# Seven pairs' attention scores from fp32r high and low parts, and another order in the opening, on eight cores

## The chip, the cores and the metric

The kernel runs on all eight cores of one Trainium2 chip. Each core works on two of the sixteen sequences; nothing passes between the cores. The metric is the device time of the slowest core, in microseconds.

## What is computed

A macaron block over x of shape 16 x 512 x 128: half a mixture-of-experts FFN, attention, half a mixture-of-experts FFN, each behind a layernorm and each added to its input.

```python
x = x + 0.5 * ffn(layernorm(x))      # 8 experts, the best 2 of each token
x = x + attn(layernorm(x))           # 16 heads of 64, rotary on half of each head, causal
x = x + 0.5 * ffn(layernorm(x))
# in attn
scores = einsum('bhqd,bhkd->bhqk', Q, K); scores = where(causal, -inf, scores) / 8
out = einsum('bhqk,bhkd->bhqd', softmax(scores), V)
# in ffn: h = x @ Wi[e], o = h @ Wo[e], weighted by softmax(x @ Wr) of the chosen experts
```

All of it is in 32-bit floats. Where the kernel needs a product nearly as exact as fp32 at a lower price it splits both sides in an fp32r high part and an fp32r low part and sums three products: high by high, high by low, low by high.

## The kernel before

A core has two sequences (b = 0, 1) of 512 tokens, in four tiles of 128. The 16 heads go in eight pairs, so there are 16 iterations of one loop, which the text numbers 0 to 15; the two heads of a pair have 64 dimensions each and lie in partitions 0 to 63 and 64 to 127. Every engine runs its own list, written out by hand, with semaphores between them.

**One iteration p on TensorE** (`body`, in this order): scores of unit 0 (query tile 3 against 512 keys), transposes of the last pair's unit 2 probabilities, projection of Q of pair p + 2, scores of unit 1 (query tile 2 against 384 keys and tile 0 against 128), projection of K of pair p + 2, the last pair's weighting of the values, transposes of unit 0, the spreading of the denominators (`spread_den`), scores of unit 2 (query tile 1 against 256 keys), transposes of unit 1, and between them what the tables `EXTRAS` and `FIRST_EXTRAS` put there (values, output projection, router, experts, Y1 for the next sequence's FFN and Y2 for the last one's). Before each unit of scores it waits until ScalarE has copied the transposes that held the PSUM bank.

**Scores** (`scores`, L571): for each query tile two fp32 matmuls, one for each head, with a stationary side of 64 x 128 and a moving side of 64 x 128, 256, 384 or 512. Both come from `rot`, which holds three pairs. The first unit waits for `qk_sum`, which GpSimd raises when it has added the two rotary terms.

**VectorE in one iteration**: the maxima of unit 0 (`maxima`, L1200, a subtraction with a row maximum that also leaves PSUM), a norm or gate stage where `VECTOR` has one, rotary terms of Q for pair p + 2 (`rotate`, L1157 and L1158), maxima of unit 1, rotary terms of K, maxima of unit 2, the multiplication by the reciprocal denominators (`normalise`, L1225), then extras and `invert` (L1210 and L1213), which makes the denominators' reciprocals and spreads them 64 wide. **ScalarE**: copies of the transposes (L839), exponentials of unit 0, of unit 1, copy, exponentials of unit 2 (L827). **GpSimd**: for every `rotate` one multiplication (L1388) and one addition (L1394).

**The opening FFN** (`prologue`). TensorE runs dummy matmuls on zeros (`keep_warm`, L423), the norm's transposes, the router, then multiplies the experts' factors Wi and Wo together (`products`, L668): experts 0 to 3, five dummy matmuls in between, experts 4 to 7. ScalarE writes the high part of each half (L795) and VectorE the low part (L1280). `edge_experts` follows: eight units (token tile t, half c of the experts), each three fp32r matmuls (L415, L416, L418), each of which waits for the low part of its half. VectorE takes half 0 straight into X (`edge_mix`, L1141), ScalarE half 1 into `Z_edge` with the gates (`edge_gate`, L788), GpSimd adds pairs of three tiles of them (`edge_pairs`, L1428), and TensorE sums what is left with an identity (`edge_sum`, L496), after which VectorE adds it to X (`edge_add`, L1124). Next are the norm of the attention, its transposes, and pair 0.

Of the kernel before, what the change touches and what calls it, by code (L numbers as in the profile page):

```python
# [5 lines left out]
F32 = mybir.dt.float32  # L6
# [6 lines left out]
P = 128  # L13
# [10 lines left out]
QT = S // P  # L24
# [20 lines left out]
WARM_FACTORS = (2, 5)  # L45
# [6 lines left out]


# [149 lines left out]
def build(nc, x, w_qkv, w_o, w_r, w_i, w_out, cos_q, sin_q, cos_k, sin_k, ident_d, rank_d, mask_d, out):  # L203
    outer = ExitStack()
    with outer:
# [23 lines left out]
        with ExitStack() as st:  # L229
# [3 lines left out]
            def asem(name):  # L233
# [45 lines left out]
            zeros = asb("zeros", [P, S], F32R)  # L279

# [57 lines left out]
                asem(n) for n in ("pv_ready", "inv_done", "wide_done", "o_done"))  # L338
            O_BANK = 7
# [61 lines left out]
            with nc.Block() as block:  # L401

                @block.tensor
                def _(pe):
# [80 lines left out]
                    def edge_sum(edge, t0):  # L485

                        for n in range(2):
                            left = HALF // 2 if t0 + n < PAIRED[edge] else HALF
# [3 lines left out]
                            for e in range(left):  # L492
                                if t0 + n >= PAIRED[edge]:

                                    pe.wait_ge(edge_read_act, edge_gated(edge, t0 + n, e if n else HALF - 1))
                                mm = pe.matmul(edge_sums(t0)[:, n, :], ident[:, :], Z_edge[:, t0 + n, e],  # L496
                                               start=(e == 0), stop=(e == left - 1), skip_group_check=True)
# [51 lines left out]
                    def scores(b, p, u):  # L549
# [18 lines left out]
                        for i in UNITS[u]:  # L568
                            at, n, q = SCORE_AT[i], (i + 1) * P, slice(i * P, (i + 1) * P)
                            for a in range(2):  # L570
                                mm = pe.matmul(unit_bank(pair, u, a)[:, at:at + n], rot[OWN[a], r, 0, q], rot[OWN[a], r, 2, 0:n],  # L571
                                               start=(i == UNITS[u][0]), stop=(i == UNITS[u][-1]), skip_group_check=True)
                                if i == UNITS[u][-1]:
                                    mm.then_inc(scores_ready, 1)
# [180 lines left out]
                def _(act):  # L755
# [74 lines left out]

                    def copy_pt(b, sh, p, u, heads=(0, 1)):
# [60 lines left out]
                    def body(b, first, last):  # L892
                        for p in range(NPAIR):
# [7 lines left out]
                            exps(b, p, 0)  # L901
                            if first and p == 1:
# [256 lines left out]

# [444 lines left out]
```

## Time and profile before

| | us |
|---|---|
| median of 3 runs (lowest, highest) | 247.98 (247.94, 248.69) |
| profiled execution, its time | 247.42 |
| its span on the slowest core, core 2 | 245.6 |
| busy TensorE, share of the span | 236.1, 96% |
| busy VectorE | 182.9, 74% |
| busy ScalarE | 158.6, 65% |
| busy GpSimd | 120.7, 49% |

The spans of the eight cores lie between 244.5 and 245.6 us. A row of a timeline has the start, the duration and the count of a run of like instructions, and in brackets the idle time ahead of it with what ended it; a matmul's recorded duration overlaps the next one's, so that prices of TensorE are taken from start to start. A row of busy time by stretch has the stretch, its length, then the busy time and count of TensorE, PEld (the load of the stationary side), VectorE, ScalarE and GpSimd, the granted clock as a share of 2.4 GHz, and two columns on DMA. Inputs are all read by about 20 us.

### The profile page before, as it was taken

To read this page: it belongs to the slowest core of one execution; us is meant where nothing else is said; L and a number is where in the kernel's file an instruction comes from. 1 tells how busy PE (TensorE), PEld (TensorE's weight loads), DVE (VectorE), ACT (ScalarE), POOL (GpSimd) and SP (SyncE) were. 2 spreads that over 40 slices of the span, in tenths; PEclk is the share of its full clock that TensorE was granted. 3 is DMA by queue.
4 is the path that set the end of the run, shared out by engine and by line. 5 is a ranking of instruction groups with operands and counts; after the bars stand their busy time and mean duration, and the time that the engine had idled before them with its cause. 6 is when DMAs were issued, how large, how long until landed. Compare 5 with 4: busy or idle time off the path is not lost.

```text
span 245.6 us, 4477 instructions; the slowest of 8 cores (244.5 to 245.6 us)
## 1 busy us (share of the span) xinstructions
PE 236.1 (96%) x1432; PEld 157.4 (64%) x1432; DVE 182.9 (74%) x622; ACT 158.6 (65%) x488; POOL 120.7 (49%) x116
## 2 busy tenths in 40 slices
PE   7998999989999999999999999989999999999995
PEld 6776655565656657556765665655757655766864
DVE  3777899979897767977766559678585994744794
ACT  2266348586757564767668776777867578584573
POOL 3024848982848489646180707263725260404534
PEclk9999999979999999999999999999999999999999
DMA  5991000000000000000000000000000000000011
GB/s 123 292 313 72 0 1 0 3 0 1 3 0 1 0 3 1 1 3 0 0 3 0 1 3 1 0 0 3 0 4 0 0 3 0 1 0 4 0 32 53
DMA packets 4342, 5.69 MB, mean 23 GB/s; under 512 B 608, under 2 KB 2912, under 8 KB 4192
## 3 DMA queue, kind: packets, MB, share of 16 engines
q1 hardware_dynamic: 3616, 5.18, 6.9%
q10 hardware_dynamic: 704, 0.24, 0.4%
q8 instruction: 11, 0.18, 0.3%
q14 instruction: 11, 0.09, 0.1%
HBM read 4.89 MB, written 0.52 MB: 22 GB/s over the span
## 4 chain that ended last, share of the span: by engine, by line
PE 66%; DVE 14%; ACT 12%; issue 4%; POOL 3%; DVEq 0%; POOLq 0%
PE banks L571 13%; PE banks L585 12%; PE banks L608 10%; PE banks L641 6%; ACT probs L827 6%; DVE probs L1200 4%; PE banks L415 4%; PE banks L418 3%; PE banks L416 3%; PE banks L423 3%; ACT probsT L839 2%; PE banks L542 2%; PE banks L621 2%; DVE rot L1158 2%; DVE rot L1157 2%
## 5 line engine op out<-in xcount | busy, mean ns | idle before, releaser
L827 ACT ACTIVATE probs<-probs,negmax 128x512 f32<-128x512 f32 (+3 forms) x128 | 70.5, 554 | 23.6 <-DVE negmax L1200 23.5
L1200 DVE CUSTOM_DVE_ANT_0 probs<-banks,causal 128x512 f32<-128x512 f32 (+3 forms) x128 | 55.9, 483 | 24.6 <-PE banks L571 24.6
L839 ACT ACTIVATE probsT<-banks 128x512 f32<-128x512 f32 (+3 forms) x128 | 48.7, 434 | 29.4 <-PE banks L585 29.2
L1388 POOL TENSOR_TENSOR rot<-rot,tables 128x512 f32<-128x512 f32 x30 | 38.6, 1286 | 58.6 <-DVE rot L1158 56.4
L585 PEld LDWEIGHTS banks<-ident,probs 128*128 128x128 f32 x320 | 35.4, 142 | 30.0 <-issue 17.5
L571 PE MATMUL banks<-rot 64*128 64x512 f32 (+3 forms) x256 | 47.3, 468 | 3.0 <-ACT probsT L839 2.9
L585 PE MATMUL banks<-ident,probs 128*128 128x128 f32 x320 | 47.1, 282 | 0.1
L1394 POOL TENSOR_TENSOR rot<-rot 128x512 f32<-128x512 f32 x30 | 38.9, 1296 | 2.4
L608 PE MATMUL banks<-probsT,V 128*64 128x128 f32 (+3 forms) x256 | 38.2, 439 | 0.0
L571 PEld LDWEIGHTS banks<-rot 64*128 64x128 f32 x256 | 20.9, 186 | 20.0 <-ACT probsT L839 9.9
L827 ACT ACTIVATION_READ_ACCUMULATOR probs<-probs,negmax 128x1 f32 x128 | 24.4, 191 | 0.0
L608 PEld LDWEIGHTS banks<-probsT,V 128*64 128x64 f32 x256 | 15.8, 136 | 13.2 <-issue 10.6
L1408 POOL TENSOR_TENSOR Z<-Z 128x512 f32<-128x512 f32 x8 | 10.2, 1274 | 24.5 <-DVE Z L1114 24.3
L1158 DVE STREAM_SHUFFLE rot<-banks 128x512 f32<-128x512 f32 x30 | 22.0, 735 | 0.0
L1157 DVE TENSOR_TENSOR rot<-banks,tables 128x512 f32<-128x512 f32 x30 | 20.5, 683 | 0.0
L423 PE MATMUL banks<-zeros 128*128 128x512 f32 x48 | 15.3, 446 | 1.3 <-POOL zeros L1458 1.3
L542 PE MATMUL banks<-xT_hi,W_hi 128*128 128x512 f32 x32 | 15.3, 479 | 0.5 <-ACT xT_hi L768 0.3
L641 PEld LDWEIGHTS banks<-WoT,OT 128*128 128x128 f32 x128 | 15.1, 192 | 1.0 <-issue 0.8
L641 PE MATMUL banks<-WoT,OT 128*128 128x128 f32 x128 | 15.7, 276 | 0.0
L546 PE MATMUL banks<-xT_lo,W_hi 128*128 128x512 f32 x32 | 12.9, 403 | 0.3 <-DVE xT_lo L1034 0.3
L415 PE MATMUL banks<-M_hi,xT_hi 128*128 128x512 f32 x30 | 13.0, 435 | 0.1
L817 ACT ACTIVATE V<-banks 128x512 f32<-128x512 f32 x16 | 9.5, 600 | 5.0 <-PE banks L418 4.9
(108 smaller groups left out, 342.0 us busy)
## 6 DMA issues: line engine op xcount, KB each, us to landing
wn<-in_L_attn_W_qkv_dram SPq DMA_DIRECT2D x1, 1024.0 KB, 10.5
probsT<-in_L_ffn_Wi_dram SPq DMA_DIRECT2D x2, 256.0 KB, 5.3
probsT<-in_L_ffn_Wo_dram SPq DMA_DIRECT2D x2, 256.0 KB, 7.1
wn<-in_L_attn_W_qkv_dram SPq DMA_DIRECT2D x1, 512.0 KB, 11.0
WoT<-in_L_attn_W_o_dram SPq DMA_DIRECT2D x1, 512.0 KB, 11.2
tables<-in_cos_q_dram SPq DMA_DIRECT2D x1, 256.0 KB, 9.3
tables<-in_sin_q_dram SPq DMA_DIRECT2D x1, 256.0 KB, 9.2
tables<-in_cos_k_dram SPq DMA_DIRECT2D x1, 256.0 KB, 8.7
```

The source lines that it names most:

```text
L415: pe.matmul(o, l_hi, r_hi, start=True, stop=False)
L571: mm = pe.matmul(unit_bank(pair, u, a)[:, at:at + n], rot[OWN[a], r, 0, q], rot[OWN[a], r, 2, 0:n], start=(i == UNITS[u][0]), stop=(i == U ...
L585: mm = pe.transpose(unit_bank(pair, u, a)[:, to:to + P], probs[:, a, at:at + P], ident[:, :])
L608: mm = pe.matmul(banks[a * DK:(a + 1) * DK, O_BANK, j * P:S], V[:, j, hd * DK:(hd + 1) * DK], probsT[:, a, j, j * P:S], start=(j == QT - 1 ...
L641: mm = pe.matmul(o[:, i * P:(i + 1) * P], OT[:, p, i * P:(i + 1) * P], WoT[:, p, :], start=(p == pairs[0] and (i == 0 or last and i == QT ...
L827: ex = act.activation(probs[:, a, cols], probs[:, a, cols], ACT.Exp, scale=-1.0, bias=negmax[:, a, i:i + 1], accum_out=den[:, p % 2, i, a: ...
L839: cp = act.activation(probsT[:, a, 0:i + 1, i * P:(i + 1) * P], of.rearrange("p (j c) -> p j c", c=P), ACT.Copy)
L1157: dve.tensor_tensor(rot[:, r, n, :], o, tables[:, n, :], ALU.mult)
L1158: dve.stream_shuffle(rot[:, r, n + 1, :], o, mask=swap).then_inc(shared_read_dve, 1)
L1200: mx = dve.tensor_tensor_reduce(probs[:, a, cols], unit_bank(pair, u, a)[:, at:at + (i + 1) * P], causal[:, S - (i + 1) * P:S], -1.0, 3e38 ...
L1388: pool.tensor_tensor(rot[:, r, n + 1, :], rot[:, r, n + 1, :], tables[:, n + 1, :], ALU.mult).then_inc(sin_done, 1)
L1394: pool.tensor_tensor(rot[:, r, n, :], rot[:, r, n, :], rot[:, r, n + 1, :], ALU.add).then_inc(qk_sum, 1)
```

## The change

Pairs 4, 5, 7, 8, 9, 12 and 13 (`SPLIT_PAIRS`) get their scores from parts. In iteration p - 1 ScalarE copies Q and K of the pair to fp32r (`high_qk`, behind the exponentials of unit 0, one instruction of 128 x 1024), VectorE subtracts that from Q and K (`low_qk`, ahead of the maxima of unit 2, one instruction of 128 x 1024), and in iteration p TensorE runs three fp32r matmuls for each head and query tile, in rounds of the two heads, in place of one fp32 matmul; the pair's first unit waits for the low parts. The parts have two slots, taken in turn. In the opening FFN one dummy matmul stands between the two products instead of five, `edge_experts` does unit (2, 0) ahead of (0, 1), and the second `edge_sum` takes three of tile 3's experts first, then tile 2, then tile 3's last one. In iteration 1 VectorE runs the maxima of unit 1, `rotate` of Q and `invert` in this order; it ran `invert`, `rotate` and the maxima.

```diff
-WARM_FACTORS = (2, 5)
+WARM_FACTORS = (2, 1)
+SPLIT_PAIRS = [4, 5, 7, 8, 9, 12, 13]
...
+            EDGE_ORDER = [[(0, 0), (1, 0), (2, 0), (0, 1), (1, 1), (3, 0), (2, 1), (3, 1)],
+                          [(0, 0), (1, 0), (0, 1), (1, 1), (2, 0), (3, 0), (2, 1), (3, 1)]]
+            SUM_ORDER = [[(0, 0), (0, 1), (1, 0), (1, 1)],
+                         [(1, 0), (1, 1), (1, 2), (0, 0), (0, 1), (1, 3)]]
             def edge_order(edge):
-                return [(t0 + n, c) for t0 in range(0, QT, 2) for c in range(2) for n in range(2)]
+                return EDGE_ORDER[edge]
...
-                        if u == 0:
+                        if u == 0 and pair not in SPLIT_PAIRS:
                             pe.wait_ge(qk_sum, 2 * pair + 2)
+                        elif u == 0:
+                            pe.wait_ge(parts_low, SPLIT_PAIRS.index(pair) + 1)
...
+                            hi, lo = qk_hi[:, pair % 2], qk_lo[:, pair % 2]
+                            passes = [(hi, hi), (hi, lo), (lo, hi)] if pair in SPLIT_PAIRS else [None]
+                            for n_, parts in enumerate(passes):
+                                for a in range(2):
+                                    if pair in SPLIT_PAIRS:
+                                        left, right = parts[0][OWN[a], 0, q], parts[1][OWN[a], 1, 0:n]
+                                    else:
+                                        left, right = rot[OWN[a], r, 0, q], rot[OWN[a], r, 2, 0:n]
...
+                    def high_qk(b, sh, p):
+                        act.wait_ge(qk_sum, 2 * k + 2)
+                        if k - 2 in SPLIT_PAIRS:
+                            act.wait_ge(scores_ready, unit_no(k - 2, 2, 1) + 1)
+                        act.activation(qk_hi[:, k % 2, :, :], rot[:, r, 0:3:2, :], ACT.Copy).then_inc(parts_high, 1)
...
                             exps(b, p, 0)
+                            if started and not (last and nsh):
+                                high_qk(b, nsh, pn)
...
+                    def low_qk(b, sh, p):
+                        dve.wait_ge(parts_high, SPLIT_PAIRS.index(k) + 1)
+                        dve.tensor_tensor(qk_lo[:, k % 2, :, :], rot[:, r, 0:3:2, :], qk_hi[:, k % 2, :, :].bitcast(F32),
+                                          ALU.subtract).then_inc(parts_low, 1)
...
                             if first and p == 1:
                                 full("1", b, 1)
+                                maxima(b, p, 1)
+                                rotate(b, nsh, pn, 0)
                                 invert(b, 0, 0)
-                            own(b, p, "a", first, last)
-                            if started and more:
-                                rotate(b, nsh, pn, 0)
-                            run(extras(p, "mid", first, last), b)
-                            maxima(b, p, 1)
+                            else:
+                                own(b, p, "a", first, last)
+                                if started and more:
+                                    rotate(b, nsh, pn, 0)
+                                run(extras(p, "mid", first, last), b)
+                                maxima(b, p, 1)
...
+                            if started and not (last and sh1):
+                                low_qk(b, sh1, p1)
```

## Rows read from the trace of the kernel before

**Rows 1.** The page: shares of the chain that ended last, by engine.

```profile
PE 66%; DVE 14%; ACT 12%; issue 4%; POOL 3%; DVEq 0%; POOLq 0%
```

**Rows 2.** Span and mean granted clock of core 3.

```profile
core 3: 245.4 us, clock 0.998
```

**Rows 3.** Timeline of TensorE, core 2, iteration 7: start, duration, instructions.

```profile
118.75 1.13 PE L571 MATMUL banks<-rot 64*128 64x512 f32 x4
119.81 0.66 PE L585 MATMUL banks<-ident,probs 128*128 128x128 f32 x4
...
120.54 0.40 PE L543 MATMUL banks<-xT_hi,W_lo 128*128 128x512 f32 x1
120.78 0.40 PE L546 MATMUL banks<-xT_lo,W_hi 128*128 128x512 f32 x1
121.10 1.14 PE L571 MATMUL banks<-rot 64*128 64x384 f32 x8
122.17 0.50 PE L542 MATMUL banks<-xT_hi,W_hi 128*128 128x512 f32 x1
...
125.37 1.09 PE L585 MATMUL banks<-ident,probs 128*128 128x128 f32 x8
126.29 0.60 PE L621 MATMUL banks<-ident,inv_wide 128*128 128x128 f32 x4
126.82 0.70 PE L571 MATMUL banks<-rot 64*128 64x256 f32 x4
127.46 0.50 PE L415 MATMUL banks<-W_hi,xT_hi 128*128 128x512 f32 x1
```

**Rows 4.** Line L571 from 118.85 to 118.95 us: durations in ns, starts.

```profile
L571 PEld LDWEIGHTS banks<-rot x4: 183/184/186, 118.7 to 118.9; 64*128 64x128 f32 x4
L571 PE MATMUL banks<-rot x2: 693/694/694, 118.7 to 118.8; 64*128 64x512 f32 x2
```

**Rows 5.** Timelines of VectorE and ScalarE, core 2: SBUF prices.

```profile
30.73 0.67 DVE L1180 TENSOR_TENSOR rot<-rot 128x512 f32<-128x512 f32 x1
...
19.23 3.28 ACT L878 ACTIVATE W_hi<-wn 128x512 fp32r<-128x512 f32 x6
```

**Rows 6.** Timelines of VectorE and ScalarE, core 2: idle time at the two places.

```profile
77.56 0.42 DVE L1200 CUSTOM_DVE_ANT_0 probs<-banks,causal 128x256 f32<-128x256 f32 x1 [1.42 <-PE banks L571]
...
127.56 0.42 DVE L1200 CUSTOM_DVE_ANT_0 probs<-banks,causal 128x256 f32<-128x256 f32 x1 [2.34 <-PE banks L571]
...
112.70 0.61 ACT L827 ACTIVATE probs<-probs,negmax 128x384 f32<-128x384 f32 x1 [1.01 <-DVE negmax L1200]
```

**Rows 7.** Busy time by stretch, core 2: iteration 5.

```profile
96.10:106.30 10.20, 10.20 (x67) 6.25 (x67) 9.98 (x41) 6.60 (x20) 6.67 (x8) 1.00 0.00 1
```

**Rows 8.** Timeline of TensorE, core 0, opening FFN.

```profile
10.48 1.39 PE L423 MATMUL banks<-zeros 128*128 128x512 f32 x5
11.71 1.05 PE L668 MATMUL banks<-probsT 128*128 128x128 f32 x8
12.52 0.48 PE L415 MATMUL banks<-M_hi,xT_hi 128*128 128x512 f32 x1
...
19.94 1.60 PE L496 MATMUL banks<-probsT,ident 128*128 128x128 f32 x12 [0.46 <-POOL probsT L1428]
```

**Rows 9.** Timelines of VectorE and ScalarE, core 0, opening FFN.

```profile
11.60 0.68 DVE L1280 TENSOR_TENSOR M_lo<-banks,M_hi 128x512 fp32r<-128x512 f32 x1
...
17.94 2.18 ACT L788 ACTIVATE probsT<-banks,gate 128x128 f32<-128x128 f32 x8 [0.51 <-PE banks L418]
```

**Rows 10.** Timelines of VectorE, GpSimd and TensorE, core 0, iteration 1.

```profile
45.42 1.28 DVE L1213 COPY inv_wide<-inv_den 128x512 f32<-128x512 f32 x1
...
45.13 1.29 POOL L1388 TENSOR_TENSOR rot<-rot,tables 128x512 f32<-128x512 f32 x1
...
51.26 0.70 PE L571 MATMUL banks<-rot 64*128 64x256 f32 x4 [1.01 <-ACT probsT L839]
```

**Rows 11.** Busy time by stretch, core 2, after its idle time in iteration 1.

```profile
53.00:54.00 1.00, 1.00 (x5) 0.70 (x4) 0.39 (x2) 0.68 (x5) 0.92 (x2) 0.50 0.00 0
```

More of the change, by code:

```diff
@@ L341, in build, with sum_order @@
             FIRST_ROTATED = [(0, 2), (0, 0), (1, 2), (1, 0)]
+            EDGE_ORDER = [[(0, 0), (1, 0), (2, 0), (0, 1), (1, 1), (3, 0), (2, 1), (3, 1)],
+                          [(0, 0), (1, 0), (0, 1), (1, 1), (2, 0), (3, 0), (2, 1), (3, 1)]]
+            SUM_ORDER = [[(0, 0), (0, 1), (1, 0), (1, 1)],
+                         [(1, 0), (1, 1), (1, 2), (0, 0), (0, 1), (1, 3)]]
             def edge_order(edge):
-                return [(t0 + n, c) for t0 in range(0, QT, 2) for c in range(2) for n in range(2)]
+                return EDGE_ORDER[edge]
+            def sum_order(edge, t0):
+                if edge == 0:
+                    return SUM_ORDER[t0 // 2]
+                return [(n, e) for n in range(2) for e in range(HALF // 2 if t0 + n < PAIRED[edge] else HALF)]
             def edge_count(edge, t, c):
@@ L485, in edge_sum @@
                     def edge_sum(edge, t0):
-                        for n in range(2):
-                            left = HALF // 2 if t0 + n < PAIRED[edge] else HALF
+                        units = sum_order(edge, t0)
+                        for at, (n, e) in enumerate(units):
                             if t0 + n < PAIRED[edge]:
                                 pe.wait_ge(edge_paired, edge_pairs_done(edge, t0 + n))
[L492 to L497, printed above, removed]
+                            else:
+                                pe.wait_ge(edge_read_act, edge_gated(edge, t0 + n, e if n else HALF - 1))
+                            mm = pe.matmul(edge_sums(t0)[:, n, :], ident[:, :], Z_edge[:, t0 + n, e],
+                                           start=(at == 0), stop=(at == len(units) - 1), skip_group_check=True)
                         mm.then_inc(edge_half_sum, 1)
@@ L569, in scores @@
                             at, n, q = SCORE_AT[i], (i + 1) * P, slice(i * P, (i + 1) * P)
[L570 to L574, printed above, removed]
+                            hi, lo = qk_hi[:, pair % 2], qk_lo[:, pair % 2]
[6 more added lines that the diff above has]
+                                        left, right = rot[OWN[a], r, 0, q], rot[OWN[a], r, 2, 0:n]
+                                    ends = i == UNITS[u][-1] and n_ == len(passes) - 1
+                                    mm = pe.matmul(unit_bank(pair, u, a)[:, at:at + n], left, right,
+                                                   start=(i == UNITS[u][0] and n_ == 0), stop=ends, skip_group_check=True)
+                                    if ends:
+                                        mm.then_inc(scores_ready, 1)
                     def turn_probs(b, sh, p, u, heads=(0, 1)):
@@ L1337, in body @@
                                 own(b, p, "b", first, last)
+                            sh1, p1 = after(p, 1)
+                            if started and not (last and sh1):
+                                low_qk(b, sh1, p1)
                             own(b, p, "c", first, last)
```

10 lines of the change are left out of this document (added).

## The prediction

> **What bounds the kernel now.** I read the shares of the chain first: two thirds of the chain that ended last lie on TensorE, the rest on VectorE and ScalarE in turns [rows 1]. Then I read the chain in order of time. From iteration 4 on it stays on TensorE for whole iterations: 4, 5, 7, 8, 12 and 13 nearly throughout, 9 in its second half. In 1, 3, 6 and 10 it goes from VectorE's maxima over ScalarE's exponentials and copy back to the scores of unit 2. So a cheaper score counts in the seven pairs as TensorE's own time, as long as nothing else comes late there. Next come TensorE's timeline for prices, VectorE's and ScalarE's for the idle time where the new instructions go, and the opening on core 0, which waits for no transfer there. Against the profiled execution (247.42, of which 245.6 are the span) I work with spans; 1.8 lie around the span, and the median is 0.56 above this execution.
>
> **The scores of one pair, before.** Unit 0 runs from 118.75 to 119.81, 1.06; unit 1 from 121.10 to 122.17, 1.07; unit 2 from 126.82 to 127.46, 0.64; together 2.77 [rows 3]. At 2.4 GHz four passes over 512 columns are 0.85, over 384 + 128 again 0.85, over 256 columns 0.43. All three units are 0.2 longer than that, as if each had a fixed 0.2 for its first load and for the change of array shape. And these sums hold for both heads at once: two matmuls and their loads start together, 128 x 512 each, and the second pair of loads begins at 118.9 while the first pair of matmuls, of the same partitions, still runs [rows 4].
>
> **The same, after.** Three rounds of both heads. An fp32r matmul of 512 columns is followed by the next after 0.24 [rows 3]; I take 0.23 for a round. Unit 0: 0.2 + 3 x 0.23 = 0.89, a gain of 0.17. With few columns the load binds: eight transposes of 128 columns run at 0.92 for eight, 0.115 each [rows 3], although 128 columns are only 0.053 of streaming. So a round of 128 takes 0.115, of 256 about 0.12, of 384 about 0.17. Unit 1: 0.2 + 3 x 0.17 + 3 x 0.115 = 1.06, no gain. Unit 2: 0.2 + 3 x 0.12 = 0.56, a gain of 0.08. That is 0.25 a pair. The other end is streaming alone, 3/4 of 2.13, a gain of 0.53. The row nearest to the unknown (loads of 64 partitions, pairwise at once) is the transposes' one, but it is of full height; I take 0.35. Pair 9 is bound by VectorE in its first half and pair 5 sits in an iteration where VectorE is busy 9.98 of 10.20 [rows 7], so I count 6.5 pairs: **2.3**, from 1.6 (6.5 x 0.25) to 3.5 (6.5 x 0.53).
>
> At this place a rule speaks against the change. The pair of loads at 118.9 did overlap the running matmuls of its own partitions [rows 4]. The Trainium skill, "TensorE: Matmul & The Clock Gate", Part 3, The mechanism, says that loads overlap running matmuls only when the row group differs; by it every round would show its load. The price, from the transposes' row: fp32 has two load rounds for a tile and the split three, so one more load of 0.115 would be bare in each of four tiles, 0.46 a pair, which takes the whole gain of 0.35 and more. The trace disagrees with it for fp32; for fp32r in half height nothing here shows it, and so it is a rival below.
>
> **What the parts cost.** ScalarE's copy: six of 512 columns take 3.28, 0.547 each, so 1.1 at most for 1,024 [rows 5]. It stands where ScalarE waits for VectorE's maxima, 1.01 in iteration 6 [rows 6] and about 1.0 in the other six. In iterations 3 and 6 the chain goes through just these exponentials, so up to 0.1 each shows. Queued behind it: the exponentials of unit 1 and the copies which free banks for the scores of unit 2. VectorE's subtraction: 0.67 for 512 columns [rows 5], so 1.2 to 1.35. It stands ahead of the maxima of unit 2, where VectorE is idle for 1.42 in iteration 3 and 2.34 in iteration 7 [rows 6]; both hide it, but with little left in 3 and 6. Queued behind it: those maxima, then `normalise`. No extra wait shows: the rotary sums of GpSimd for pair p + 1 were queued in iteration p - 1, and in the tightest case (pair 7, in iteration 5) they end some 4 us before ScalarE reaches its copy. GpSimd itself gets nothing. I count 0.15 lost, from 0 to 1.0 if the cover is gone in half of the seven iterations.
>
> **The opening.** Five dummies stand from 10.48 to 11.71 on core 0 [rows 8], 0.25 each. One instead of five brings the second product forward by 0.9, to 10.8. But the experts' first unit, 0.8 behind it, needs the low part of half 0, which VectorE works on from 11.60 to 12.2 [rows 9], so it starts at 12.27 and not at 12.52 [rows 8]: 0.25. Unit (2, 0) fills the wait for half 1, 0.18. ScalarE waited 0.51 for unit (2, 1) and began at 17.94 [rows 9]; it begins at 17.5, and now (0, 1) is one unit later, which ScalarE only just absorbs: 0.45. The last sum started at 19.94 because GpSimd's pair of tile 2 came late [rows 8], and then did its 12 records in 1.6. Taking three of tile 3's experts first leaves three matmuls behind ScalarE's last gate, so it ends some 0.6 sooner. What is late next is the norm, VectorE and GpSimd, all of it released by this sum. Sum 1.05 on core 0; on core 2 the second product waits for its factors anyway, leaving 0.55. The slowest core decides: **0.8**, from 0.5 to 1.1.
>
> **Iteration 1.** TensorE stood still for 1.01 before the scores of unit 2 [rows 10], because ScalarE's exponentials of unit 1 came late behind `invert` and `rotate` on VectorE. `invert`'s copy took 1.28 [rows 10], where its other instances take 0.43: GpSimd's multiplication ran from 45.13 to 46.42 [rows 10], and the copy ended behind it. With the maxima first the exponentials start 2.2 sooner. But `invert` now meets the multiplication that `rotate` of Q releases, at about 48.4; its copy ends at about 50.0, and `spread_den`, due at 49.65, waits 0.4 for it. So the scores of unit 2 start at 50.55, and not at 51.26: **0.7**, from 0 to 1.0. Moved `rotate` costs the sums of pair 3 some 0.2, with 20 us to spare. What is late next is the logits' copy, which moves with the exponentials of unit 2.
>
> **The slowest core.** After that idle time core 2 ran at half the clock (1.2 GHz) from 53 to 56 [rows 11]; other cores did not. With a shorter stall I expect it not to, and then core 3 with 245.4 [rows 2] is the one to start from, not 245.6.
>
> **The sum.** 245.4 - 2.3 + 0.15 - 0.8 - 0.7 = 241.75. With 1.8 around the span 243.55, and with 0.56 between this execution and the median **244.1**.
>
> **The rivals.** First, *loads show, or the parts' cover is gone*: the scores gain nothing, and 244.1 + 2.15 = 246.3. For it speaks that the narrow rounds are bound by loads already; against it the overlap of loads in [rows 4]. Chance 0.15. Second, *streaming alone counts*, 0.53 a pair: 3.5 for 2.3, so 242.9, and with both orders at their upper ends 242.3. Chance 0.12. Third, *the clock falls in the opening*: with four dummies fewer TensorE is idle for some 0.85 from 10.0 and for 0.6 from 11.6, and a like gap cost core 2 its clock in iteration 1. Three us at half rate would cost about 1.5, so 245.6; against it, seven cores kept their clock over a gap of 1.0. Chance 0.07. Fourth, the other side: *the two heads' fp32r matmuls run one after another*. Then a round is two matmuls: unit 0 0.2 + 6 x 0.23 = 1.58, unit 1 0.2 + 6 x 0.17 + 6 x 0.115 = 1.91, unit 2 0.2 + 6 x 0.12 = 0.92, in all 4.41 for 2.77, a loss of 1.64 in each of seven pairs and 11.5 in all: 244.1 + 2.3 + 11.5 = 257.9. The point from which it decides: the change loses once a round of unit 0 takes over 0.33. Against it: fp32 heads do run together; for it: nothing shows fp32r in half height. Chance 0.08. A last way, that the fp32r passes run as fp32 ones do, is ruled out by the 0.24 of [rows 3].
>
> **How the numbers follow.** The forecast has 0.58, and a range of its own from 243.2 to 245.2. 242.2 to 246.7 holds it and the first three rivals (0.92), less their tails. A measurement here can tell about 0.3% (0.7 us) from no change. Faster by more than that: all cases but the fourth rival and a fourth of the first, 0.88; within it 0.04; slower 0.08.
>
> **What would show the steps.** In pairs 4, 7, 8, 12 and 13 the start-to-start times of the units: 0.89, 1.06 and 0.56, two heads' records starting together. Bare loads would show as rounds of 0.3 in unit 0; serial heads as rounds of 0.46. VectorE's subtraction at 1.2 to 1.35 with idle time left before the maxima of unit 2, ScalarE's copy at 1.1 with its exponentials of unit 1 at most 0.1 later. The experts' eight units without a gap, the last sum ending about 1.1 sooner on core 0. In iteration 1 a gap of 0.4 before `spread_den` for 1.01 before the scores, and no core at half clock. The forecast is wrong if a round costs other than I take it, or if VectorE's iterations 5 and 9 swallow what the pairs give.

## The result, and the profile after

The changed kernel takes **244.85 us** (median of 4 runs, 244.55 to 245.18), the kernel before 248.13 in the same session (247.94 to 248.69): a ratio of 0.9878, 95% interval [0.9843, 0.9913]. The forecast was 244.1. One execution of all (262.39, of the kernel `low part 5 behind the gates` further down) had two cores at a lower clock and is left out of its median. The profiled execution took 245.01, of which 243.2 are the span of core 6, the slowest; the eight spans lie between 241.7 and 243.2. No core lost its clock: core 2 of before, at half clock for 3 us [rows 11], has no such stretch now.

The page: busy time, and shares of the chain that ended last (before: [rows 1]).

```profile
PE 232.6 (96%) x1484; PEld 160.7 (66%) x1484; DVE 195.0 (80%) x629; ACT 165.7 (68%) x495; POOL 127.0 (52%) x116
...
PE 61%; DVE 17%; ACT 13%; issue 4%; POOL 4%; DVEq 0%; POOLq 0%; ACTq 0%
```

TensorE's share of the chain fell by 5 points and VectorE's rose by 3. TensorE is still busy for 96% of the span: the win is shorter work, not filled gaps.

The next fence is TensorE's timeline after, core 0, the three units of pair 4 (line L598). Set it against [rows 3], which is the same form of unit before.

```profile
81.44 0.50 PE L598 MATMUL banks<-qk_hi 64*128 64x512 f32 x2
81.77 0.40 PE L598 MATMUL banks<-qk_lo,qk_hi 64*128 64x512 f32 x2
82.01 0.40 PE L598 MATMUL banks<-qk_hi,qk_lo 64*128 64x512 f32 x2
82.34 0.65 PE L612 MATMUL banks<-ident,probs 128*128 128x128 f32 x4
...
84.32 0.44 PE L598 MATMUL banks<-qk_hi 64*128 64x384 f32 x2
84.60 0.33 PE L598 MATMUL banks<-qk_lo,qk_hi 64*128 64x384 f32 x2
84.77 0.34 PE L598 MATMUL banks<-qk_hi,qk_lo 64*128 64x384 f32 x2
84.95 0.22 PE L598 MATMUL banks<-qk_hi 64*128 64x128 f32 x2
85.01 0.27 PE L598 MATMUL banks<-qk_lo,qk_hi 64*128 64x128 f32 x2
85.12 0.27 PE L598 MATMUL banks<-qk_hi,qk_lo 64*128 64x128 f32 x2
...
90.17 0.39 PE L598 MATMUL banks<-qk_hi 64*128 64x256 f32 x2
90.39 0.28 PE L598 MATMUL banks<-qk_lo,qk_hi 64*128 64x256 f32 x2
90.51 0.28 PE L598 MATMUL banks<-qk_hi,qk_lo 64*128 64x256 f32 x2
90.72 0.51 PE L432 MATMUL banks<-M_hi,xT_hi 128*128 128x512 f32 x1
```

Read the starts. Unit 0 takes 82.34 - 81.44 = 0.90 instead of 1.06 (forecast 0.89), unit 2 takes 0.55 instead of 0.64 (0.56). Unit 1 is followed by an idle moment here; where work follows at once, on core 6 from 97.80 to 98.81, it takes 1.01 instead of 1.07 (1.06). A pair takes 2.46 for 2.77, 0.31 less; the forecast took 0.35. From start to start a round of both heads that follows another costs 0.24 at 512 columns, 0.17 to 0.18 at 384, 0.12 at 256 and 0.06 to 0.11 at 128. The first and the last round of a unit are up to 0.1 longer (0.33 each in unit 0), which is the fixed part of the unit. The two matmuls of a record start within 0.01 us of each other: the heads run together. And the load of the second round's stationary side lies inside the first round's matmuls, which run from 81.44 to 81.94 on the same partitions (PEld, core 0 after):

```profile
81.55 0.19 PEld L598 LDWEIGHTS banks<-qk_lo,qk_hi 64*128 64x128 f32 x2
```

**Where the time went on one core.** This table is worked out from TensorE's timelines on core 0: from one pair's first score to the next pair's, and the stretch before the first.

| core 0 | first score | it. 0 | 1 | 2 | 3 | 4 | 5 | 6 | 7 | 8 | 9 | 10 | 11 | 12 | 13 | 14 |
|---|---|---|---|---|---|---|---|---|---|---|---|---|---|---|---|---|
| before | 32.67 | 9.12 | 13.47 | 12.76 | 13.81 | 13.67 | 10.21 | 12.45 | 11.87 | 13.67 | 11.92 | 10.93 | 11.50 | 12.36 | 10.43 | 10.95 |
| after | 31.92 | 9.11 | 13.06 | **13.52** | 13.83 | 13.54 | 9.90 | 12.49 | 11.57 | 13.37 | 11.68 | 10.92 | 11.52 | 12.06 | 10.13 | 10.94 |

The opening gave 0.75. The seven split pairs gave 0.13 + 0.31 + 0.30 + 0.30 + 0.24 + 0.30 + 0.30 = 1.88, and iteration 6, where the parts of pair 7 are made, took 0.04. Iteration 1 gave 0.41. And iteration 2, which the change does not touch, grew by **0.76**. What follows the first score of pair 15 is 33.0 in both. Together 2.2, the difference of core 0's two spans, 244.8 and 242.6.

Why iteration 2 grew is seen on VectorE and GpSimd. Core 0 after: VectorE's routing ranks (for each token, the place of each expert among the eight), then GpSimd's instructions of the same time.

```profile
52.65 0.18 DVE L1083 TENSOR_REDUCE top<-logit 128x4 f32<-128x32 f32 x1 [0.29 <-ACT logit L799]
52.75 1.41 DVE L1086 TENSOR_TENSOR ge<-logit 128x256 f32<-128x256 f32 x1
54.08 1.25 DVE L1089 TENSOR_TENSOR below_top<-logit,top 128x32 f32<-128x32 f32 x1
...
52.60 1.28 POOL L1453 TENSOR_TENSOR rot<-rot 128x512 f32<-128x512 f32 x1
53.96 1.33 POOL L1512 TENSOR_TENSOR W_lo<-wn,W_hi 128x512 fp32r<-128x512 f32 x1
```

`below_top` works on 32 columns and took 1.25 us; its record ends at 55.33, when GpSimd's instruction ends (53.96 + 1.33 = 55.29). The same place before, core 0:

```profile
54.45 1.16 DVE L1044 TENSOR_TENSOR ge<-logit 128x256 f32<-128x256 f32 x1
55.53 0.18 DVE L1047 TENSOR_TENSOR below_top<-logit,top 128x32 f32<-128x32 f32 x1
...
54.04 1.29 POOL L1453 TENSOR_TENSOR W_lo<-wn,W_hi 128x512 fp32r<-128x512 f32 x1
```

Before, VectorE came so late that `ge` alone met a GpSimd instruction, the subtraction `W_lo`, and `below_top` had nothing to wait for. After, `ge` meets GpSimd's sum and `below_top` the subtraction: two waits for one. Measured from the first score of core 0 (31.92 after, 32.67 before), the ranks start 0.94 sooner (52.65 for 54.34) and the subtraction 0.67 later (53.96 for 54.04), a shift of 1.6 between the two engines. The ranks last from 52.65 to 56.69, 4.0 us, and lasted 2.8 before (54.34 to 57.11 on core 0). The wait comes out at the far end as a gap of TensorE, in the timeline of core 0 after, which [rows 10] showed one iteration earlier:

```profile
63.11 0.70 PE L598 MATMUL banks<-rot 64*128 64x256 f32 x4 [0.88 <-ACT probsT L879]
```

### The profile page after: what moved, and what is told of

Its sections match the earlier page's. It is cut to its first block, busy times and chain, and to the rows that moved or that the text cites. A ratio compares the mean times of both kernels' runs of the same rounds, so it can differ in the third digit from the quotient of the medians.

```text
span 243.2 us, 4597 instructions; the slowest of 8 cores (241.7 to 243.2 us)
## 1 busy us (share of the span) xinstructions
PE 232.6 (96%) x1484; PEld 160.7 (66%) x1484; DVE 195.0 (80%) x629; ACT 165.7 (68%) x495; POOL 127.0 (52%) x116
## 4 chain that ended last, share of the span: by engine, by line
PE 61%; DVE 17%; ACT 13%; issue 4%; POOL 4%; DVEq 0%; POOLq 0%; ACTq 0%
PE banks L612 12%; PE banks L598 12%; PE banks L635 11%; ACT probs L854 6%; PE banks L668 6%; DVE probs L1253 4%; PE banks L432 3%; ACT probsT L879 3%; PE banks L558 3%; PE banks L435 2%; PE banks L433 2%; PE banks L440 2%; ACT probsT L815 2%; PE banks L648 2%; POOL W_lo L1512 2%
## 5 line engine op out<-in xcount | busy, mean ns | idle before, releaser
L1447 POOL TENSOR_TENSOR rot<-rot,tables 128x512 f32<-128x512 f32 x30 | 43.9, 1462 | 52.8 <-DVE rot L1200 50.6
L598 PE MATMUL banks<-rot 64*128 64x512 f32 (+3 forms) x144 | 26.4, 467 | 3.3 <-ACT probsT L879 3.3
L598 PEld LDWEIGHTS banks<-rot 64*128 64x128 f32 x144 | 11.8, 185 | 12.8 <-ACT probsT L879 6.7
L559 PE MATMUL banks<-xT_hi,W_lo 128*128 128x512 f32 x32 | 12.6, 395 | 0.0
```

Source lines behind the costliest of these rows:

```text
L598: mm = pe.matmul(unit_bank(pair, u, a)[:, at:at + n], left, right, start=(i == UNITS[u][0] and n_ == 0), stop=ends, skip_group_check=True)
L1447: pool.tensor_tensor(rot[:, r, n + 1, :], rot[:, r, n + 1, :], tables[:, n + 1, :], ALU.mult).then_inc(sin_done, 1)
```

## The experiments

Ratios are to the kernel before, run in the same session on the same chip.

| kernel | us | ratio, 95% interval |
|---|---|---|
| changed kernel | 244.85 | 0.9878 [0.9843, 0.9913] |
| no split pairs | 246.76 | 0.9962 [0.9947, 0.9976] |
| parts made, scores in fp32 | 246.98 | 0.9956 [0.9936, 0.9977] |
| scores split, parts of five pairs left out | 245.01 | 0.9880 [0.9847, 0.9914] |
| heads apart in a block | 244.91 | 0.9871 [0.9831, 0.9912] |
| heads apart in a unit | 247.69 | one run |
| fourteen split pairs | 251.03 | 1.0115 [1.0077, 1.0153] |
| old iteration 1 | 244.46 | 0.9869 [0.9852, 0.9886] |
| low part of the weights earlier | **243.53** | 0.9830 [0.9814, 0.9847] |
| the same, with the old iteration 1 | 243.57 | 0.9830 [0.9804, 0.9855] |
| the same, low part 5 behind the gates | 243.54 | 0.9834 [0.9809, 0.9858] |
| old opening | 246.06 | 0.9931 [0.9916, 0.9947] |
| old dummies, new orders | 244.98 | 0.9899 [0.9862, 0.9937] |

### What the split is worth, and what its parts cost

```diff
-SPLIT_PAIRS = [4, 5, 7, 8, 9, 12, 13]
+SPLIT_PAIRS = []
```

> The changed kernel with no pair split; both new orders stay. If the seven splits give what the units' start-to-start times of the changed kernel show (0.32 a pair on TensorE, less some 0.1 to 0.2 lost in iterations 4 and 6): iterations 4, 5, 7, 8, 9, 12, 13 go back to 13.67, 10.21, 11.87, 13.67, 11.92, 12.36, 10.43 and the time rises by 1.8 to 1.9, to 246.7. If the parts' work on VectorE, whose subtraction shares something with GpSimd, costs more elsewhere than the iterations show, it rises by under 1.0.

Measured: 246.76. The split is worth 246.76 - 244.85 = 1.9. On core 0, iterations 4 to 9, 12 and 13 are back at 13.66, 10.21, 12.45, 11.87, 13.67, 11.91, 12.36 and 10.43, all within 0.01 of before.

Parts made for nothing:

```diff
-                            passes = [(hi, hi), (hi, lo), (lo, hi)] if pair in SPLIT_PAIRS else [None]
+                            passes = [None]
...
-                                    if pair in SPLIT_PAIRS:
+                                    if parts is not None:
```

> Both parts are still made for the seven pairs and the scores still wait for them, but all scores are computed in fp32 from the rotated Q and K as before; so the difference to the kernel without any split pairs (246.76 us) is the price of the copy and the subtraction alone. Theory A (both are hidden in idle time, 0.15 us in sum as predicted): 246.9 us, iterations 4, 5, 7, 8, 9, 12, 13 within 0.05 us of the lengths of before. Theory B (they cost up to the bound of 1.0 us, because the subtraction stands between rotation and the next maxima and blocks GpSimd's sums): 247.6 to 247.8.

Split scores with the parts of the first two pairs alone (the second change stands in `high_qk` and in `low_qk`):

```diff
-                            pe.wait_ge(parts_low, SPLIT_PAIRS.index(pair) + 1)
+                            pe.wait_ge(qk_sum, 2 * pair + 2)
+                            pe.wait_ge(parts_low, min(SPLIT_PAIRS.index(pair), 1) + 1)
...
-                        if k not in SPLIT_PAIRS:
+                        if k not in SPLIT_PAIRS[:2]:
                             return
```

> All seven pairs are scored in three passes, but the high and low parts are made only for the first two of them; the five later pairs read those stale parts (so these scores are not the reference's), and wait for their own rotated Q and K all the same. Difference to the changed kernel: five copies of 1.04 us and five subtractions of 1.47 us less. Theory A (they cost nothing but some 0.02 us each): 244.7 to 244.85. Theory B (the parts cost 0.15 us each at their place): 244.0 to 244.1.

Measured: 246.98 with the parts alone, and 245.01 without five of them. From the first score of pair 0 to that of pair 15, core 0 takes 179.53 with the parts alone; without any split 180.18, of which 0.71 are iteration 3's (14.54 instead of 13.83, the wait of the gates that comes further down), so 179.47. It takes 177.66 without five parts, and 177.64 in the changed kernel. So the parts cost 0.06 in all, and the medians (0.2 dearer with the parts alone, 0.2 dearer without five of them) can't tell it from nothing: Theory A both times, nearer to 0.0 than to the forecast's 0.15. They are not cheap in themselves (line L1210, VectorE's subtraction, and line L869, ScalarE's copy, core 0 after: ns min/median/max):

```profile
L1210 DVE TENSOR_TENSOR qk_lo<-rot,qk_hi x7: 1352/1359/2118, 75.1 to 182.8; 128x1024 fp32r<-128x1024 f32 x7
...
L869 ACT ACTIVATE qk_hi<-rot x7: 1042/1044/1047, 72.1 to 179.9; 128x1024 fp32r<-128x1024 f32 x7
```

Together they are 17 us of work in idle time. How thin the cover is, VectorE's timeline of core 0 after shows behind the first two subtractions:

```profile
75.05 1.36 DVE L1210 TENSOR_TENSOR qk_lo<-rot,qk_hi 128x1024 fp32r<-128x1024 f32 x1
76.57 0.43 DVE L1253 CUSTOM_DVE_ANT_0 probs<-banks,causal 128x256 f32<-128x256 f32 x1 [0.17 <-PE banks L598]
...
88.55 2.12 DVE L1210 TENSOR_TENSOR qk_lo<-rot,qk_hi 128x1024 fp32r<-128x1024 f32 x1
90.82 0.42 DVE L1253 CUSTOM_DVE_ANT_0 probs<-banks,causal 128x256 f32<-128x256 f32 x1 [0.15 <-PE banks L598]
```

These are iterations 3 and 4. There and in iteration 6 some 0.16 us are left (iteration 3 had 1.42 before [rows 6]); in iterations 7, 8, 11 and 12 it is 0.79 to 0.99.

### Fourteen pairs instead of seven

```diff
-SPLIT_PAIRS = [4, 5, 7, 8, 9, 12, 13]
+SPLIT_PAIRS = list(range(2, 16))
```

> Fourteen pairs (2 to 15) instead of seven are scored in three passes. Theory A (what a split pair wins is won on TensorE, about 0.30 us each, wherever the pair lies, and its parts are hidden everywhere): 244.85 - 7 x 0.3 = 242.8 us. Theory B (the seven other iterations have VectorE on the path: the gate stage, rotation and invert leave no idle time for a subtraction of 1.36 us, and the lock with GpSimd comes on top): each of the seven iterations 1.0 us longer after a win of 0.3, 249.8 us; those that lengthen are the ones with gates and ranks (2, 3, 6), by over 1 us, the others not.

Measured: 251.03, slower than before, and 6.2 over the changed kernel. Theory B has the sign and about the size, but not the places. Of the 6.2, core 0, which kept its clock, shows 4.9 (its span is 247.5 for 242.6). The slowest core, core 4 with 249.2, also lost its clock. In iteration 1 TensorE stood still for 1.6 on every core, and then ran at about half clock for some 7 us on core 4, and for a shorter time on cores 2 and 5. Iteration 1 took 16.20 on core 4 and 14.06 on core 0. Core 4, one microsecond of it (the granted clock is the 0.50):

```profile
54.00:55.00 1.00, 1.00 (x3) 0.86 (x4) 0.29 (x3) 0.68 (x5) 1.00 (x1) 0.50 0.00 0
```

So part of the agreement with Theory B's 249.8 is luck: it had no loss of clock in it. As for the places, core 0 grew against the changed kernel in iterations 1 (+0.99), 3 (+0.57), 5 (+0.83), 6 (+0.21), 10 (+1.25), 13 (+0.52) and 14 (+1.14), and only iterations 2 (-0.24) and 11 (-0.30) shrank. Ranks and gates are not what they share. The largest, iteration 10, is lost at the end of iteration 9, where VectorE has no idle time (VectorE, core 0, this kernel):

```profile
152.28 1.98 DVE L1053 TENSOR_SCALAR xn<-X,meanvar 128x128 f32<-128x128 f32 x4
154.18 2.31 DVE L1210 TENSOR_TENSOR qk_lo<-rot,qk_hi 128x1024 fp32r<-128x1024 f32 x1
```

The same place in the changed kernel, where pair 10 has no parts:

```profile
149.79 1.99 DVE L1053 TENSOR_SCALAR xn<-X,meanvar 128x128 f32<-128x128 f32 x4
151.69 0.41 DVE L1253 CUSTOM_DVE_ANT_0 probs<-banks,causal 128x256 f32<-128x256 f32 x1
```

The norm, the subtraction and the maxima stand back to back; the subtraction takes 2.31 instead of 1.36, and everything behind it in VectorE's order is that much later. In the seven pairs of the change VectorE still waits for scores behind the subtraction.

### Do the two heads need to alternate?

In each block three passes of head 0, then three of head 1:

```diff
-                            for n_, parts in enumerate(passes):
-                                for a in range(2):
+                            for a in range(2):
+                                for n_, parts in enumerate(passes):
```

> The scores of the seven split pairs are issued head after head in each block (three passes of head 0, then three of head 1) and not pass by pass with the heads in turn; the sums are the same. Theory A (TensorE issues in order, and only neighbours in the queue that use different row groups run at once): of the six matmuls of a block only the third of head 0 and the first of head 1, and the last of head 1 and the first of the next block, overlap, so four slots instead of three; the units of a pair take 2.45 x 4/3 = 3.27 us instead of 2.45, 0.8 more, times 6.5 pairs = 5.3: 250.1 us, unit 0 at 1.15 to 1.25 us instead of 0.89. Theory B (no two of them overlap at all, the rival on record): units doubled, 2.4 us more in each pair, 258 to 260. Theory C (the order in the queue does not matter): 244.85, unit 0 still 0.89.

Measured: 244.91, as the changed kernel; unit 0 takes 82.05 - 81.14 = 0.91. TensorE, core 0, this kernel: the first matmul of each head, here in one row, start 0.01 apart, though two matmuls of head 0 lie between them in the program; the two later rounds likewise, at 81.48 and 81.71.

```profile
81.14 0.50 PE L598 MATMUL banks<-qk_hi 64*128 64x512 f32 x2
...
82.05 0.66 PE L612 MATMUL banks<-ident,probs 128*128 128x128 f32 x4
```

So Theory C, which I held for the least likely. How far this goes was tried by putting a whole unit of head 0 ahead, six matmuls in unit 1:

```diff
-                        for i in UNITS[u]:
+                        whole = pair in SPLIT_PAIRS
+                        for i, a_ in ([(i, a) for a in range(2) for i in UNITS[u]] if whole else
+                                      [(i, None) for i in UNITS[u]]):
...
-                                for a in range(2):
+                                for a in (a_,) if whole else range(2):
```

> In the seven split pairs each unit is issued for head 0 in full (six matmuls in unit 1), then for head 1. In the run with three matmuls of one head ahead of the other the units took what they take with the heads in turn. Theory A (each row group takes its matmuls from the queue on its own, however many of the other stand ahead): unit 1 1.01 us as before, 244.9 us. Theory B (it looks ahead only some few matmuls): the second block of head 0 has to be done before head 1 starts, so unit 1 takes 1.3 to 1.7 us, units 0 and 2 unchanged, some 2 to 4 us more: 247 to 249.

Measured: 247.69. Iterations 5, 7, 8, 12 and 13 are longer by 0.44 to 0.48 than in the changed kernel; the seven together cost 2.7 on core 0. (Iteration 3 is 14.53 there, the wait that the changed kernel's slowest core has too.) TensorE, core 0, unit 1 of pair 4 (the scores are at L600 here):

```profile
85.02 0.44 PE L600 MATMUL banks<-qk_hi 64*128 64x384 f32 x1
...
85.48 0.33 PE L600 MATMUL banks<-qk_hi,qk_lo 64*128 64x384 f32 x1
85.48 0.44 PE L600 MATMUL banks<-qk_hi 64*128 64x384 f32 x2
...
86.50 0.50 PE L558 MATMUL banks<-xT_hi,W_hi 128*128 128x512 f32 x1
```

Head 1's first matmul (the `qk_hi` of 384 columns at 85.48) starts with head 0's third, 0.46 late, and the unit takes 1.48 instead of about 1.01. Theory B. At 85.48 three of head 0's matmuls, those of 128 columns, were still to start (the first at 85.65), and TensorE took up head 1 past them; at 85.30, with four still to start, it had not.

### Iteration 1 and what it did to iteration 2

VectorE's order in iteration 1 back as before:

```diff
                                 full("1", b, 1)
+                                invert(b, 0, 0)
+                                rotate(b, nsh, pn, 0)
                                 maxima(b, p, 1)
-                                rotate(b, nsh, pn, 0)
-                                invert(b, 0, 0)
```

> The changed kernel with iteration 1 in the old order (invert, rotate, maxima of unit 1). Theory A (the new order moves the router stage of VectorE into GpSimd's last two instructions, and instructions with two SBUF inputs wait there for the end of GpSimd's): iteration 1 is 13.47 and iteration 2 12.76 again, 0.35 shorter together, 244.5. Theory B (iteration 2 is longer because of the earlier opening or the splits, and not for the order): iteration 1 rises by 0.4, iteration 2 stays at 13.5, 245.3.

Iteration 1 is 13.47 and iteration 2 12.75, in sum 0.36 less than in the changed kernel, as Theory A had it, and the time is 244.46. So this part of the change costs about 0.4, where I had counted a gain of 0.7. It is the iterations that show it, on every core; the difference of the medians alone is inside the intervals. The other way to take the wait away is to move what VectorE waits for, a 1.3 us subtraction of GpSimd that makes a low part of the attention's weights (number 4 of six, the first being 0):

```diff
-LOWER_WEIGHTS = {1: (4,), 2: (5,)}
+LOWER_WEIGHTS = {0: (4,), 2: (5,)}
```

> The changed kernel with one GpSimd instruction moved: the low part of weight piece 4 is made in iteration 0 and not in iteration 1. Theory A: below_top has no GpSimd instruction to wait for, takes 0.19 in place of 1.25, the router stage ends 1.0 sooner, the 0.88 of idle TensorE in iteration 2 goes, iteration 2 is 12.7 to 12.8 long, 244.1. Theory B (the router stage is long for its own sake, or for ScalarE): below_top stays at 1.25, 244.9.

Iteration 2 is 12.56 on core 0 and the time is **243.53**, the shortest of all, 1.3 below the changed kernel. On the changed kernel's own order VectorE now reads (core 0, this kernel):

```profile
54.50 0.18 DVE L1089 TENSOR_TENSOR below_top<-logit,top 128x32 f32<-128x32 f32 x1
```

`ge`, 1.41 from 53.17, still waits for GpSimd's sum; `below_top` is back at 0.18. Does the new order of iteration 1 pay now that its price is gone?

> Low part 4 of the weights in iteration 0, and iteration 1 in the order of the kernel before (invert, rotation, maxima of unit 1). Theory A (with the wait in iteration 2's ranking gone, the new order of iteration 1 is worth its own 0.4 us): iteration 1 at 13.47, iteration 2 at 12.6, 243.9 us, 0.4 over the kernel with only the weights moved. Theory B (the two edits do the same thing, so together no more than one of them: what iteration 1 gives back iteration 2 takes): iteration 2 at 12.2, sum of both as with the weights moved alone, 243.5 us.

The edit is both diffs together. Measured: 243.57, the time of Theory B, but by a way that neither had: iteration 2 stays at 12.57, and iteration 1 is 12.88, shorter than with the new order (13.05), not 13.47. The cause is again the pair of engines. `invert`'s copy, 1.28 before [rows 10], here starts when GpSimd's sum is two thirds done and takes 0.69 (VectorE, then GpSimd, core 0, this kernel):

```profile
44.01 0.69 DVE L1266 COPY inv_wide<-inv_den 128x512 f32<-128x512 f32 x1
...
43.14 1.28 POOL L1453 TENSOR_TENSOR rot<-rot 128x512 f32<-128x512 f32 x1
44.50 1.35 POOL L1447 TENSOR_TENSOR rot<-rot,tables 128x512 f32<-128x512 f32 x1
```

Moving GpSimd's subtraction to iteration 0 shifted the multiplication to 13.24 us behind the first score, from 12.44 with the old order alone. The copy, at 12.75 in both, now comes ahead of it and has only the rest of the sum to wait for. With that, maxima first or maxima last makes no difference that these runs can tell.

There is one more such wait, on few cores of each run. On cores 5 and 6 of the run with the weights moved (on core 6 of the changed kernel, its slowest) iteration 3 takes 14.5 instead of 13.8. Core 6 after, VectorE's gates, then GpSimd:

```profile
63.91 1.33 DVE L1135 TENSOR_TENSOR chosen<-expo,taken 128x32 f32<-128x32 f32 x1
65.34 1.25 DVE L1140 TENSOR_TENSOR gate<-chosen,inv_scaled 128x32 f32<-128x32 f32 x1
...
63.91 1.28 POOL L1453 TENSOR_TENSOR rot<-rot 128x512 f32<-128x512 f32 x1
65.27 1.28 POOL L1512 TENSOR_TENSOR W_lo<-wn,W_hi 128x512 fp32r<-128x512 f32 x1
```

`chosen` and GpSimd's sum start together at 63.91 and `chosen` waits (1.33); so `gate` comes to the subtraction and waits too (1.25). On the other cores `chosen` gets through first, in 0.19, and `gate` waits for the sum only (1.09 to 1.19): one wait instead of two. On top of the edit before, GpSimd's subtraction was made to wait until the gates are through:

```diff
                             for n in LOWER_WEIGHTS.get(p, ()) if first else ():
+                                if n == 5:
+                                    pool.wait_ge(max_done, unit_no(pair_no(b, 0, p), 2, 0) + 1)
                                 lower_weights(n)
```

> Low part 4 of the weights is made in iteration 0 as in the run before this one that moved it, and GpSimd now also waits with low part 5 until VectorE has made the first maxima of unit 2 of pair 2, so that it no longer runs beside the small gate instructions. Theory A (GpSimd's subtraction with two inputs in SBUF blocks VectorE's small instructions with two inputs in SBUF, and which of them it meets differs between cores): the last gate instruction takes some 0.2 instead of 1.26 us on cores 5 and 6, iteration 3 is 13.8 us on all cores instead of 14.5 on these two, and the slowest core is set by its start alone: 0.5 less, 243.0 us. Theory B (those two cores are slow in that iteration for another reason): 14.5 stays on some core and 243.5 us.

Iteration 3 is 13.81 to 13.83 on all eight cores. That alone would show little, as the run with the heads apart in a block has no core at 14.5 either. But here core 7 has the late `chosen`, and its `gate` finds no subtraction (VectorE, core 7, this kernel):

```profile
62.63 1.32 DVE L1135 TENSOR_TENSOR chosen<-expo,taken 128x32 f32<-128x32 f32 x1
64.06 0.19 DVE L1140 TENSOR_TENSOR gate<-chosen,inv_scaled 128x32 f32<-128x32 f32 x1
```

Its iteration 3 takes 13.81. So the cause is the one named, the second wait. The time is 243.54, no shorter than without this edit: in the profiled execution core 3 was slowest, with 242.4 against 241.1 to 241.5 of the others, and it was late from the start (first score at 32.58, the others at 31.46 to 31.84; TensorE had waited 0.90 there for a transfer of factors). One source of delay went, and another core's late start set the end.

### The opening

All of it back to before:

```diff
-WARM_FACTORS = (2, 1)
+WARM_FACTORS = (2, 5)
...
-            EDGE_ORDER = [[(0, 0), (1, 0), (2, 0), (0, 1), (1, 1), (3, 0), (2, 1), (3, 1)],
+            EDGE_ORDER = [[(0, 0), (1, 0), (0, 1), (1, 1), (2, 0), (3, 0), (2, 1), (3, 1)],
...
-                         [(1, 0), (1, 1), (1, 2), (0, 0), (0, 1), (1, 3)]]
+                         [(0, 0), (0, 1), (1, 0), (1, 1), (1, 2), (1, 3)]]
```

> The changed kernel with the opening as before (five dummy matmuls, old orders of units and of the last sum). The first scores of core 0 start at 32.67 and not at 31.92, iterations 1 to 15 keep their lengths: 0.75 more, 245.6. If what the opening gains is taken back later (its shift is not carried through), the time stays at 244.9.

Then the dummies alone back to five:

> Five dummy matmuls ahead of the second product of factors as in the kernel before, but the new orders of experts and sums. Theory A (the dummies were on the path, 0.25 of the forecast): first expert unit 0.25 later, 245.1 us. Theory B (the trace shows the first unit at 12.52 us with five dummies as with one, waiting for VectorE's low part; only the orders brought the gain): 244.85 us, and the start of the first scores as in the changed kernel. Theory C (the four dummies cost their whole 0.8 to 0.9): 245.7 us.

The old opening takes 246.06, 1.2 over the changed kernel where 0.75 was expected; the old dummies alone 244.98, the same within what these runs can tell. So the orders bring the gain and the dummies little. TensorE, core 0 after:

```profile
10.92 1.05 PE L695 MATMUL banks<-probsT 128*128 128x128 f32 x8
12.52 0.47 PE L432 MATMUL banks<-M_hi,xT_hi 128*128 128x512 f32 x1 [0.55 <-DVE M_lo L1333]
...
18.11 2.71 PE L512 MATMUL banks<-probsT,ident 128*128 128x128 f32 x20
20.57 3.24 PE L440 MATMUL banks<-zeros 128*128 128x512 f32 x13
```

The second product starts 0.8 sooner than in [rows 8], and the first expert unit at the same 12.52: it waits for VectorE's low part instead. (Everything of this run is 0.12 later up to here, as the first product is.) From there on there is no gap, the 20 sums follow at once, and the last dummies start at 20.57 instead of 21.30. Measured from the first product (9.79 after, 9.67 before), which takes transfers out, the first score comes after 22.13 instead of 23.00, 0.87 less; with old dummies after 22.27 (9.37 to 31.64).

## Why the prediction came out as it did

**The scores.** 2.3 forecast (0.35 x 6.5), 1.9 measured. The mechanism held and the size was somewhat high. A pair gives 0.31; the rounds of 512, 384 and 256 columns were sized right, those of 128 are cheaper than the 0.115 taken from the transposes (0.06 and 0.11). The count of pairs was off in its parts: of pairs 5 and 9, for which I took off half a pair, 5 gave its whole 0.31 and 9 gave 0.24; pair 4, counted in full, gave 0.13. The trace shows where pair 4 lost it: its unit 1 lasts from 84.32 to 85.54, 1.22 instead of 1.01, because the projection of K starts late. VectorE's last reading of the projected Q ends 0.1 ahead of that start, at 85.44; that this is what it waited for was not tested.

**The rule that spoke against it.** The second round's load starts at 81.55, inside the first round's matmuls, and unit 0 takes 0.90: no load is bare. The Trainium skill's rule for loads ("TensorE: Matmul & The Clock Gate", Part 3, The mechanism) does not hold for these fp32r matmuls of half height, as it did not for the fp32 ones [rows 4]. The rival of serial heads fell too: the heads run together even where the program puts three matmuls of one ahead.

**The parts.** 0.15 forecast, 0.06 measured with them alone, and nothing when five of the seven pairs' were left out. The copy took 1.04 (at most 1.1 forecast), the subtraction 1.36 (1.2 to 1.35), and iteration 3 grew by 0.02 and 6 by 0.04, the two where I said that little cover was left. I wrote that GpSimd itself gets nothing. It does wait: core 0 shows a multiplication of 2.15 us at most, where its longest was 1.33 before. It costs nothing that the runs show.

**The opening.** 0.8 forecast and 1.05 on core 0; 0.87 measured on core 0 and 1.2 by the medians. Its first term, 0.25 for four dummies, is worth 0.12 to 0.14 on core 0: from the first product to the first expert unit 2.73 instead of 2.85, to the first score 22.13 instead of 22.27. I had that unit start at 12.27, right behind the low part; it starts 0.15 behind the end of its record (11.69 + 0.68). The terms for the order carried the rest.

**Iteration 1.** This step failed. I forecast 0.7 from 51.26 back to 50.55; the scores of unit 2 start at 49.44 and their gap is gone: counted from the iteration's start they come 1.06 sooner, more than forecast. But `invert`'s copy took only 0.43, and GpSimd's multiplication waited for it (1.53); the wait that I had put on the copy fell on the next subtraction, `xT_lo`, 1.76 long. Core 0 after:

```profile
47.73 0.43 DVE L1266 COPY inv_wide<-inv_den 128x512 f32<-128x512 f32 x1
48.08 1.76 DVE L1076 TENSOR_TENSOR xT_lo<-xT_full,xT_hi 128x512 fp32r<-128x512 f32 x1
...
47.76 1.53 POOL L1447 TENSOR_TENSOR rot<-rot,tables 128x512 f32<-128x512 f32 x1 [0.76 <-DVE rot L1200]
```

TensorE then stood still for 0.42, at 51.16, ahead of the router's product, waiting for VectorE. The new order gave 0.41 in the iteration and took 0.76 in the next, where VectorE comes to the ranks 0.94 sooner and GpSimd to its subtraction of the weights 0.67 later. The 0.67 is the moved `rotate` (0.4) and the multiplication's wait for the copy. I had asked what is late next and stopped at the logits' copy, which comes before the ranks. In sum the step was -0.7 + 0.35: 1.05 us. The range of this term, from 0 to 1.0, was too narrow: it had no end below nothing.

**The slowest core.** Core 2 kept its clock, as expected. Not foreseen: core 6 had its own wait of 0.7 in iteration 3's gates, and is the slowest by just this. On the other side, core 3's 245.4 held a late start (first score at 33.23, where the other cores have 31.96 to 32.89), which no core has after; that gave some 0.5 that I had not counted.

**What the end is made of.** In spans the forecast missed by 1.45: 241.75 forecast, 243.2 measured. Iteration 1 makes 1.05 of it, the scores 0.4 and core 6's gates 0.7; the parts (0.1) and core 3's late start (0.5) stand against them, which leaves 1.5. The time missed by only 0.75 because I had added 0.56 between the profiled execution and the median. This time the profiled execution lay 0.16 above the median (245.01 and 244.85), so 0.7 of the agreement is luck.

## What to carry to other kernels

Work made for a cheaper matmul is free only where its engine has idle time behind it. Against the kernel with no split pair, seven pairs gave 1.9 us and fourteen lost about 4 (3 of it on a core that kept its clock), so place such work by the idle time of the engine it goes to, pair by pair. When an order on VectorE is changed, list GpSimd's instructions of the next two iterations beside VectorE's with two SBUF inputs: a shift of 1.6 us between the two engines cost 0.8 here, and moving one GpSimd instruction was worth more (1.3 us) than the reordering itself. And look at every core: which one meets such a wait differs from run to run.

## What the hardware showed that I had not expected

**VectorE and GpSimd wait for each other, and small instructions suffer most.** 32 columns took 1.25 us instead of 0.18, and ended with GpSimd's instruction. Longer ones end well behind it: the subtraction took 2.12 and 2.31 instead of 1.36 and in the second case ended 1.1 behind GpSimd's sum (156.49 and 155.40), `xT_lo` took 1.76 instead of 0.70. `invert`'s copy, with one input, took 1.28 instead of 0.43. And GpSimd's multiplication took 1.53 and 2.15 instead of 1.28 where it came second. In the stretches shown the maxima, which read the scores from PSUM, and the reductions did not. The Trainium skill, "SBUF — State Buffer", SBUF: two separate sides, says that an instruction of VectorE with two SBUF inputs and one of GpSimd that reads SBUF exclude each other, and that the first to start holds the port for the whole instruction. The trace agrees, in both directions, with the numbers above.

**TensorE mixes row groups from further down its queue.** With three matmuls of head 0 ahead in the program, head 1 started at the same time (0.91 for the unit); with six ahead it started 0.46 late, with head 0's third, when three more of head 0's had not started. What sets this limit was not tried.
